# A second batch's attention front in plain float32, an earlier start of the projection weights, two tiles turned on TensorE, and new queue orders

## The edit

Batch 1's front joins batch 0's in plain float32: its turned context and its query and key are copied once each, and its projections and energies are one float32 matmul where a split product had three. The four loads of batch 0's context, two on SyncE's and two on ScalarE's queue, become one on SyncE's, with batch 1's context right behind it and ahead of x; so ScalarE's queue begins with the projection weights. The projection weights' high and low parts are made from the copy in SBUF instead of the PSUM bank, and two scratch tiles now share memory with the weights' tiles. The last two tiles of the second layer norm (batch 3) are turned in float32 by TensorE and split behind that, instead of split first and turned by DMA. The last output tile is finished and stored in two halves, from two queues. Seven filler matmuls ahead of batch 2's energies are gone. The orders of work on all five queues are new; that of TensorE stands whole in the diff, those of the other four are left out but for their beginnings.

```diff
     LAST = B - 1
+    FULL = 2
 
...
-        ct_full, qk_full = sbuf("ct_full", [P, CT, S]), sbuf("qk_full", [P, 2, S])
...
+
+        def z_by_pe(b, l):
+            return b == LAST and l >= T - 2
+
+        def z_bank(l):
+            return front_ps[l - (T - 2)]
+
...
-            load_ctx0(0)
-            load_ctx0(2)
+            def store_second_half(b, l):
+                sp.wait_ge(final_done, T * b + l + 2)
+                sp.dma_start(out[b, l * P:(l + 1) * P, N // 2:N], y_rows[b % 2][:, l, N // 2:N]).then_inc(stored[b][l], 16)
+
+            load_ctx(0)
+            load_ctx(1)
             load_x(0, 0)
-            load_ctx(1)
             load_x(0, 1)
             load_x(0, 2)
             load_x(0, 3)
...
-                if b > 1 and j == 0:
+                if b > FULL and j == 0:
                     act.wait_ge(qk_done, 2 * b)
                 act.activation(ct_hi[:, j, :], turn_bank(b, j)[:, :], ACT.Copy).then_inc(ct_hi_done, 1)
 
             def project_hi(b, i):
                 act.wait_ge(qk_done, 2 * b + i + 1)
-                if b > 1 and i == 0:
+                if b > FULL and i == 0:
                     act.wait_ge(energy_done, T * b)
                 act.activation(qk_hi[:, i, :], qk_bank(b, i)[:, :], ACT.Identity, bias=(b_q, b_k)[i][:, 0:1]).then_inc(qk_hi_done, 1)
 
 
             def copy_ct(b, j):
-                act.wait_ge(turned, 1)
-                act.activation(ct_full[:, 0, :], turn_bank(b, j)[:, :], ACT.Copy).then_inc(ct_full_done, 1)
+                act.wait_ge(turned, CT * b + 1)
+                act.activation(ct_full[:, b, j, :], turn_bank(b, j)[:, :], ACT.Copy).then_inc(ct_full_done, 1)
 
             def copy_q(b, i):
-                act.wait_ge(qk_done, 1)
+                act.wait_ge(qk_done, 2 * b + 1)
                 act.wait_ge(bias_in, 32)
-                act.activation(qk_full[:, 0, :], qk_bank(b, i)[:, :], ACT.Identity, bias=b_q[:, 0:1]).then_inc(q_full_done, 1)
+                act.activation(qk_full[:, b, i, :], qk_bank(b, i)[:, :], ACT.Identity, bias=b_q[:, 0:1]).then_inc(q_full_done, 1)
 
...
                 act.activation(x_parts[:, l, 0, :], xn[:, l % 2, :], ACT.Copy).then_inc(x_hi_done, 1)
 
             def z_hi(b, l):
+                if z_by_pe(b, l):
+                    act.wait_ge(z_turned, l - (T - 2) + 1)
+                    act.wait_ge(ffn_done, T * (b - 1) + l + 1)
+                    act.activation(zt[:, l, 0:T, :].rearrange("p t c -> p (t c)"), z_bank(l)[:, :], ACT.Copy).then_inc(z_hi_done, 1)
+                    return
                 act.wait_ge(zn_done, T * b + l + 1)
...
                 act.wait_ge(v_done, 2 * n - 1)
                 act.activation(v_tanh[:, b, c], v_pair[:, b, 0, c], ACT.Tanh).then_inc(v_tanh_done, 1)
 
+            def store_first_half(b, l):
+                act.wait_ge(final_done, T * b + l + 1)
+                act.dma_start(out[b, l * P:(l + 1) * P, 0:N // 2], y_rows[b % 2][:, l, 0:N // 2]).then_inc(stored[b][l], 16)
...
             def weights_qk_hi():
-                act.wait_ge(w_turned, 1)
-                act.activation(wqk_hi[:, :], w_turn_bank[:, :], ACT.Copy).then_inc(wqk_hi_done, 1)
+                act.wait_ge(wqk_full_done, 1)
+                act.activation(wqk_hi[:, :], wqk_full[:, :], ACT.Copy).then_inc(wqk_hi_done, 1)
 
...
 
-            for t in (1, 3):
-                act.dma_start(ctx_rows[:, 0, t, :], ctx[0, t * P:(t + 1) * P, :]).then_inc(ctx0_in[t], 16)
...
             copy_ct(0, 0)
             copy_wqk()
-            turn_hi(1, 0)
+            copy_ct(1, 0)
+            gate_tanh()
+            weights_qk_hi()
             x_hi(0, 0)
-            turn_hi(1, 1)
-            weights_qk_hi()
             copy_q(0, 0)
-            gate_tanh()
             x_hi(0, 1)
-            project_hi(1, 0)
-            x_hi(0, 2)
...
             def z_lo(b, l):
                 dve.wait_ge(z_hi_done, T * b + l + 1)
+                if z_by_pe(b, l):
+                    dve.tensor_tensor(zt[:, l, T:2 * T, :].rearrange("p t c -> p (t c)"), z_bank(l)[:, :],
+                                      zt[:, l, 0:T, :].rearrange("p t c -> p (t c)"), ALU.subtract).then_inc(z_lo_done, 1)
+                    return
                 dve.tensor_tensor(z_parts[:, l, 1, :], zn[:, l % 2, :], z_parts[:, l, 0, :], ALU.subtract).then_inc(z_lo_done, 1)
...
+
+            def final_half(b, l, h):
+                n, c = T * b + l, slice(h * N // 2, (h + 1) * N // 2)
+                dve.wait_ge(f_done, n + 1)
+                dve.scalar_tensor_tensor(out=y_rows[b % 2][:, l, c], in0=ffn_ps[n % 3][:, c], scalar=f_all[:, b, l:l + 1],
+                                         in1=y_rows[b % 2][:, l, c], op0=ALU.mult, op1=ALU.add).then_inc(final_done, 1)
 
...
 
             def turn_ctx(b, j):
-                if j == 0 and b > 0:
+                if j == 0:
                     pe.wait_ge(ctx_in[b], 16)
                 if b == 2:
-                    pe.wait_ge(ct_lo_done, j + 1)
+                    pe.wait_ge((ct_full_done, ct2_full_done)[j], 2)
                 if b == 3:
                     pe.wait_ge(exp_done, T * 2 + 3 + j)
                 for t in range(T):
-                    if j == 0 and b == 0:
-                        pe.wait_ge(ctx0_in[t], 16)
                     last = pe.transpose(turn_bank(b, j)[:, t * P:(t + 1) * P], ctx_rows[:, b, t, j * P:(j + 1) * P], ident[:, :])
                 last.then_inc(turned, 1)
 
             def project(b, i):
-                if b == 0 and i == 0:
-                    pe.wait_ge(ct_full_done, 1)
-                    pe.wait_ge(ct2_full_done, 1)
+                if b < FULL and i == 0:
+                    pe.wait_ge(ct_full_done, b + 1)
+                    pe.wait_ge(ct2_full_done, b + 1)
                     pe.wait_ge(wqk_full_done, 1)
-                if b > 0 and i == 0:
-                    pe.wait_ge(ct_lo_done, CT * b)
-                if b == 1 and i == 0:
...
+                if b >= FULL and i == 0:
+                    pe.wait_ge(ct_lo_done, CT * (b - FULL + 1))
                     pe.wait_ge(wqk_lo_done, 1)
                 if b == 2:
...
+                    pe.wait_ge((q_full_done, k_full_done)[i], 2)
...
-                    if b == 0:
-                        last = pe.matmul(qk_bank(b, i)[:, :], wqk_full[:, c], ct_full[:, j, :], start=j == 0, stop=j == CT - 1)
+                    if b < FULL:
+                        last = pe.matmul(qk_bank(b, i)[:, :], wqk_full[:, c], ct_full[:, b, j, :], start=j == 0, stop=j == CT - 1)
                         continue
                     last = split_product(qk_bank(b, i)[:, :], wqk_hi[:, c], wqk_lo[:, c], ct_hi[:, j, :], ct_lo[:, j, :],
                                          j == 0, j == CT - 1)
                 last.then_inc(qk_done, 1)
 
             def energy(b, m):
...
                     pe.wait_ge(exp_done, T * b + 1)
                 c = slice(m * P, (m + 1) * P)
-                if b == 0:
-                    pe.matmul(energy_bank(b, m)[:, :], qk_full[:, 0, c], qk_full[:, 1, :], start=True, stop=True)\
+                if b < FULL:
...
+                pe.wait_ge(exp_done, T * B)
+                for j in range(T):
+                    last = pe.transpose(z_bank(l)[:, j * P:(j + 1) * P], zn[:, l % 2, j * P:(j + 1) * P], ident[:, :])
+                last.then_inc(z_turned, 1)
+
             def ffn(b, l):
                 n = T * b + l
-                pe.wait_ge(zt_in[l], 16 * (b + 1))
+                if z_by_pe(b, l):
+                    pe.wait_ge(z_lo_done, T * b + l + 1)
+                else:
+                    pe.wait_ge(zt_in[l], 16 * (b + 1))
                 if n == 0:
                     pe.wait_ge(w_lo_done, T)
...
             pe.wait_ge(warm_done, 1)
...
             project(1, 0)
             energy(0, 0)
+            turn_ctx(2, 0)
             energy(0, 1)
+            turn_ctx(2, 1)
+            energy(0, 2)
+            energy(0, 3)
             project(1, 1)
-            energy(0, 2)
-            turn_ctx(2, 0)
-            energy(0, 3)
-            turn_ctx(2, 1)
+            project(2, 0)
+            project(2, 1)
             energy(1, 0)
             energy(1, 1)
             energy(1, 2)
             energy(1, 3)
-            project(2, 0)
-            project(2, 1)
-            keep_busy(7, pv_ps[1])
             energy(2, 0)
             energy(2, 1)
             energy(2, 2)
...
             attend(1, 1)
             turn_ctx(3, 0)
-            attend(1, 2)
             turn_ctx(3, 1)
             ffn(0, 0)
-            ffn(0, 1)
             project(3, 0)
             project(3, 1)
+            ffn(0, 1)
+            attend(1, 2)
+            energy(3, 0)
+            attend(1, 3)
+            energy(3, 1)
+            energy(3, 2)
             ffn(0, 2)
-            attend(1, 3)
-            energy(3, 0)
-            energy(3, 1)
             ffn(0, 3)
+            energy(3, 3)
+            ffn(1, 0)
             attend(2, 0)
-            energy(3, 2)
```

(250 more changed lines are left out.)

322 lines of the change are left out of this document (125 added, 197 removed).

## The program it belongs to

```python
# per batch
query = ctx @ Wq.T + bq                      # (512, 128)
key = ctx @ Wk.T + bk
attention = softmax(query @ key.T, axis=-1)  # (512, 512)
x = x + tanh(g_xattn) * (layernorm(x) @ attention)
v = (layernorm(x) @ weight) * scale          # weight is 512x512, scale per column
n = max(norm(v), 1e-7)                       # per row
v = v * tanh(n) / (n + 1e-7)
o = max(norm(v), 1e-7)
out = x + tanh(g_ffn) * v * min(0.99 / o, 1)
```

## The kernel as it stood

| what | value |
|---|---|
| median of 3 runs | 138.45 us (138.25 to 138.53) |
| profiled execution, its own time | 137.51 us |
| span of the trace | 135.5 us |
| TensorE (PE) busy | 120.3 us, 89% |
| VectorE (DVE) busy | 105.5 us, 78% |
| ScalarE (ACT) busy | 83.7 us, 62% |
| GpSimd (POOL) busy | 77.5 us, 57% |
| DMA moved | 24.77 MB, mean 183 GB/s |
| transposing load of x, p or z parts, issue to landing | 3.1 to 3.4 us |

### One profiled run, no edit

The page is one execution under the profiler, slowest core; times in us unless marked ns, Lnnn a source line. Parts: engine busy times, 40 slices in busy tenths (PEclk is TensorE's granted clock), DMA queues, the critical chain, the costliest instruction groups (busy, mean ns, idle before and its releaser), DMA issues. The chain is left out here.

```text
span 135.5 us, 2002 instructions
## 1 busy us (share of the span) xinstructions
PE 120.3 (89%) x522; PEld 59.7 (44%) x523; DVE 105.5 (78%) x242; ACT 83.7 (62%) x208; POOL 77.5 (57%) x149
## 2 busy tenths in 40 slices
PE   6749999897999997999999998999899999969620
PEld 2543556554444543555454444434344444424200
DVE  0048979999989999588899799999669299581742
ACT  0535588899999768799859689951450412542220
POOL 2043697044075689799997879885924277242110
PEclk9995999999999999999999999999999999999996
DMA  4889683699999998586989937999999532767242
GB/s 134 258 244 369 236 165 143 145 236 134 301 201 215 229 274 134 160 155 125 184 164 243 225 68 183 237 153 170 229 206 239 139 75 41 188 165 213 96 155 77
DMA packets 59002, 24.77 MB, mean 183 GB/s; under 512 B 51952, under 2 KB 54256, under 8 KB 58992
## 3 DMA queue, kind: packets, MB, share of 16 engines
q1 hardware_dynamic: 57840, 24.13, 78.7%
q10 hardware_dynamic: 1152, 0.53, 1.6%
HBM read 7.87 MB, written 4.19 MB: 89 GB/s over the span
## 5 line engine op out<-in xcount | busy, mean ns | idle before, releaser
L1034 PE MATMUL ffn_ps<-w_hi,zt 128*128 128x512 f16 x64 | 24.3, 380 | 3.2 <-DVE y_rows L793 2.6
L1034 PE MATMUL pv_ps<-pt,xt 128*128 128x512 f16 x64 | 24.3, 379 | 1.1 <-DMA xt<-x_parts 1.1
L1036 PE MATMUL pv_ps<-pt,xt 128*128 128x512 f16 x64 | 24.3, 379 | 0.0
L1035 PE MATMUL pv_ps<-pt,xt 128*128 128x512 f16 x64 | 24.3, 379 | 0.0
L1036 PE MATMUL ffn_ps<-w_lo,zt 128*128 128x512 f16 x64 | 24.3, 379 | 0.0
L1035 PE MATMUL ffn_ps<-w_hi,zt 128*128 128x512 f16 x64 | 24.2, 379 | 0.0
L501 ACT ACTIVATE z_parts<-zn 128x512 f16<-128x512 f32 x16 | 10.0, 627 | 15.6 <-POOL zn L330 15.5
L508 ACT ACTIVATE squares<-ffn_ps,f_unit 128x512 bf16<-128x512 f32 x16 | 10.9, 679 | 10.3 <-PE ffn_ps L1036 10.3
L306 POOL TENSOR_SCALAR xn<-x_rows,x_nm,x_rstd 128x512 f32<-128x512 f32 x16 | 15.0, 936 | 0.9 <-DVE x_parts L738 0.7
L330 POOL TENSOR_SCALAR zn<-y_rows,y_nm,y_rstd 128x512 f32<-128x512 f32 x16 | 14.5, 907 | 1.6 <-issue 1.4
L336 POOL TENSOR_TENSOR norm<-sq_sum,half 128x2 f32<-128x2 f32 (+1 forms) x9 | 6.1, 677 | 14.5 <-ACT squares L508 14.5
(11 more groups left out here) (117 smaller groups left out, 242.6 us busy)
## 6 DMA issues: line engine op xcount, KB each, us to landing
x_rows<-in_x SPq DMA_DIRECT2D x16, 256.0 KB, 3.5
out<-y_rows SPq DMA_DIRECT2D x16, 256.0 KB, 2.3
ctx_rows<-in_ctx SPq DMA_DIRECT2D x3, 512.0 KB, 7.0
ws_rows<-in_L_ffn_weight SPq DMA_DIRECT2D x1, 1024.0 KB, 11.1
ctx_rows<-in_ctx ACTq DMA_DIRECT2D x2, 128.0 KB, 2.7
ctx_rows<-in_ctx SPq DMA_DIRECT2D x2, 128.0 KB, 2.9
scale_all<-in_L_ffn_scale SPq DMA_DIRECT2D x1, 256.0 KB, 10.7
xt<-x_parts SPq DMA_TRANSPOSE x16, 3.4
```

The source lines that it names most:

```text
L1034: pe.matmul(dst, lhs_hi, rhs_hi, start=start, stop=False)
L1035: pe.matmul(dst, lhs_lo, rhs_hi, start=False, stop=False)
L1036: return pe.matmul(dst, lhs_hi, rhs_lo, start=False, stop=stop)
```

## Forecast, written ahead of the run

TensorE, nearly always busy from about 16 us, was taken to set the time: its work plus start, waits and drain. Terms 1 + 2.1 + 1.1 - 0.6 + 0.3 = 3.9 us, about 2.6 kept: 135.8 us, range 133.2 to 139.0.

## Timing with the edit

The kernel now needs 4.5% less time.

The changed kernel takes 131.84 us (median of 4 runs, 131.53 to 132.42), the kernel before 138.35 us (4 runs, 137.12 to 138.53). The ratio is 0.9553, 95% interval 0.9488 to 0.9618, so about 6.5 us came off (6.2 by the ratio) where 2.6 were forecast. All ratios in this text leave out slow executions, over 1.5% above the fastest of the same kernel, and are to the kernel before run alongside, so they differ a little from the quotients of the medians. The two profiled executions lie closer together than the medians, 137.51 and 132.42 us, with spans of 135.5 and 130.5 us; the traces therefore explain 5.0 us.

The account below looks back on a forecast made before the run.

Parts of the forecast that it names:

- The step that failed: Across all queues: new waits behind transposing DMAs return some of the 3.9 us, leaving about 2.6; slower had chance 0.19.
- eight float32 products: Batch 1's four projection products and four energies: plain float32 instead of split products saves 8 x 0.26 = 2.1 us.
- this relief: VectorE and ScalarE, batch 1's front: two copies each replace four passes each, shortening what feeds the first attention products; unpriced.
- the loads by themselves: At the start: projection weights first on their queue and one x tile less ahead of batch 1's context save 1 us.
- The clock as a rival: Not in the prediction: rival explanation by TensorE's granted clock, 0.52 between 10 and 13.5 us before; no chance given.
- The turns on TensorE: At the end: two turns cost 2 x 0.55 us, partly fill a wait for output rows, counted as 0.6 us lost.
- one of the two late waits of 1.1 us for a bank: At the end: with the last attention product behind a feed-forward product, one 1.1 us wait for output rows goes.
- The split store: At the end: storing the last output tile in two halves gains perhaps 0.3 us.

## Review

### Why the prediction was wrong

The direction was right; the size was not: 135.8 us was forecast, 131.84 measured.

**Main cause.** The new orders of the queues carry the largest share of the gain. With the new loads and the float32 front in the old orders the kernel took 137.17 us; the same with all new orders took 133.61 us, 3.6 us less. That step also leaves out seven filler matmuls and splits the last store, but neither explains it: in the old orders the fillers only filled a wait (VectorE's last low part for batch 2's energies ended at 30.52 us, and the energies began at 30.58), and the drain behind the last product became 0.1 us shorter. Both parts of the orders count, by 0.9 to 1.3% of the time ahead of the first attention product and by 1.65 to 2.1% behind it; which of them weighs more is not clear of the noise. Behind it, what went is mostly TensorE's waits between its first and its 28th large product: 1.92 us in the old orders, 2.08 us with only the front orders new, 0.33 us with only the later orders new, 0.00 us with all new.

The step that failed is the one that said that with every queue reordered some of the gain would return as new waits behind the transposing DMAs, and took 1.3 us off. The reordering took waits away. In the kernel before, TensorE waited 0.91 us ahead of the seventh attention product for a turned x tile and 0.60 us ahead of the ninth feed-forward product for a turned z tile:

```profile
51.87 0.39 PE L1034 MATMUL pv_ps<-pt,xt 128*128 128x512 f16 x1 [0.91 <-DMA xt<-x_parts]
...
95.84 0.39 PE L1034 MATMUL ffn_ps<-w_hi,zt 128*128 128x512 f16 x1 [0.60 <-DMA zt<-z_parts]
```

The new order puts both behind products that were ready. That this move, rather than the orders of the other queues, is what removed them is read from the diff and was not run by itself.

**The float32 front.** The forecast had eight float32 products save 2.1 us of TensorE, because it took a row of four records for four matmuls. It was two: a float32 matmul is two records, 0.86 us, against 0.69 us for a split product. So this front costs TensorE 8 x 0.17 = 1.4 us. It still paid: added to the new loads in the old orders it brought 1.3 us (138.5 to 137.17), and in the traces the first attention product came 1.49 us sooner. VectorE's relief is shown for a part: one pass instead of three stood ahead of batch 1's projections, which began 1.15 us sooner (14.65 against 15.80 us). Another part of the 1.49 us is the clock, half from 16.16 to 19.57 us in the profiled execution without the float32 front; the two were not separated. The forecast named this relief but gave it no price, and put the price on TensorE, where the front costs time.

**The loads.** One microsecond was forecast from the loads by themselves. By themselves they brought none (138.5 us, ratio 1.0069), because VectorE's old order made the copies of the context wait behind statistics of x tiles that now landed later: TensorE waited 2.05 us for them. In the new orders, which put batch 0's copy first and batch 1's ahead of the last tile's statistics, they count: with the old loads back in the changed kernel it took 134.5 us, 2.7 us more (2.3 by the ratios). The loads and the order of VectorE's start worked as one change.

**The clock as a rival.** The kernel before ran at a granted clock of 0.52 between 10 and 13.5 us, and the changed one at 1.00. This is a part of the gain, but not the main cause. The eight records of batch 0's projections took 4.83 us before and 3.59 us in the changed kernel, so 1.24 of the 3.04 us by which the first large product comes sooner arise there. Yet with the new loads and the float32 front in the old orders the clock was whole up to 36 us, and the first large product started at 33.86 us, hardly sooner than the 34.01 us of the kernel before. Its executions had mean granted clocks of 0.986 to 0.998, those with all new orders 0.986 to 0.996, and the two lie 3.6 us apart. The loads act in part through the clock: with the old loads in the changed kernel the same eight records took 4.86 us, 1.27 us more than with the new ones. What the half clock costs the whole kernel was not measured.

**The end.** The turns on TensorE were priced as a loss of 0.6 us. They are a gain: with the last two z tiles turned by DMA again the kernel took 133.61 us against 131.84, 1.8 us more (1.2 by the ratios). The forecast set their 2 x 0.55 us (measured 2 x 0.44) against the wait for a free bank only, and left out that the transposing loads would have made the last two products wait, 0.87 and 1.54 us. That one of the two late waits of 1.1 us for a bank would go came out: 0.99 us of the other is left. The split store was priced at 0.3 us; the drain went from 5.81 to 5.65 us.

**How it adds up.** In ratios to the kernel before, turned into us of its 138.35:

| step | forecast | measured |
|---|---|---|
| loads and float32 front, old orders (0.9941) | 1 + 2.1 = 3.1 | 0.8 |
| all new orders, with the bank wait and the split store (0.9643) | 1.1 + 0.3 - 1.3 = 0.1 | 4.1 |
| z tiles by TensorE (0.9553) | -0.6 | 1.2 |
| sum (from unrounded steps) | 2.6 | 6.2 |

The errors went both ways: 2.3 us too much for the first step hid part of the 5.8 us too little for the other two.

### What to carry to other kernels

When every queue has a fixed order, a load that comes sooner can be worth nothing, as it was here, until the work that uses it stands ahead of work that waits for later data; price loads and orders together. Before a matmul is priced from a row, divide the row's count by the matmuls that the code issues there. A slower form of a product on TensorE can still win if it takes passes off the engine that TensorE waits for, so find that engine in the stretch first. Where a trace has no record of the clock, read TensorE's pace instead.

### What was not expected of the hardware

A float32 matmul of 128x128 by 128x512 shows as two records about 0.43 us apart, 0.86 us together at the full granted clock; the three float32r matmuls of a split product take 0.69 us.

The granted clock fell to 0.52, close to the lower of its two levels (1.2 and 2.4 GHz), between 10 and 13.5 us in the kernel before, after waits of 1.61 and 0.85 us. With the new loads alone in the old orders it fell later, 0.88 from 13.5 to 17 us and 0.82 from 17 to 24, after a wait of 2.05 us.

A view's clock of 1.00 can mean that the trace has no record yet. With the old loads in the changed kernel it reads 1.00 between 10 and 13.5 us, but the first record is at 13.77 us, and until then TensorE works at the pace of the lower level: float32 records start 0.85 us apart there and 0.43 us from then on. In the changed kernel the first record is at 10.02 us, and the transposes ahead of it start 0.21 us apart, against 0.11 us later.

The weights, issued first on ScalarE's queue, landed at 5.65 us, 1.96 us sooner than before (7.61); batch 0's context, issued at the same time on SyncE's, landed 1.11 us later (5.29 against 4.18). The Trainium skill, page "DMA: Bandwidth & Descriptors", section "Issuing engines are not separate DMA queues", says that transfers from all queues interleave on the same 16 DMA engines and that a second queue saves issue time only. The trace agrees in that the weights on one queue did not come sooner without the context on the other coming later; but the context was also one load instead of four, and the two were not separated.
